# mLSTM gate products over 128 rows, expert weight in the softmax denominator, and all expert biases in one product

## The chip, the core and the metric

The kernel runs on one core of a Trainium2 chip. Five engines work side by side, each through its own queue in order: TensorE (matrix products; in the profile PE, its weight loads PEld), VectorE (DVE), ScalarE (ACT), GpSimd (POOL) and SyncE (SP, which here issues the DMAs). They wait for each other by semaphores. The metric is the time of one execution in device microseconds: before the change the median of three runs is 938.6 us, from 935.94 to 939.63.

## The reference

A block of two layers on x of 8 sequences by 256 tokens by 128 features, with a context of the same shape, each step added to x after a layer norm:

1. cross attention with 16 heads of 8 to the context,
2. a feed-forward layer of width 384 whose values are quantised to 16 bits and whose weights to 4,
3. an mLSTM cell with 8 heads of 16,
4. four attention experts, of which each token uses two.

The change touches 3 and 4. For each sequence and head of the mLSTM:

```python
log_D = cs[:, :, None] - cs[:, None, :] + ig[:, None, :]     # below the diagonal; else -inf
D_mat = exp(log_D - max_log_D)
C = (qh @ kh.T / 4) * D_mat
h = (C / (normalizer + EPS)) @ vh
```

and for the experts:

```python
for e in range(4):
    w_tok = where(member, probs[..., e], 0.0)                 # member: among the token's top two
    att = softmax(where(valid, q @ k.T * 0.5, -1e9))          # q, k, v with biases bq, bk, bv
    y = (att @ v) @ wo[e] + bo[e]
    out += w_tok * y
```

## The kernel before, in words

Five stages run one after another: preparation and the first attention (to about 180 us), the quantised layer (to 290), the mLSTM's preparation and its loop (290 to 437), a layer norm with the router (to 464), and the expert attention (to 939.6). In each stage every engine has its own list of instructions, written out by hand in one function per engine; nothing reorders them, and waits are counts of semaphores.

*mLSTM loop* (`mlstm`, L1589 on). The exponent log_D - max_log_D of a head is a product with few rows: the gate sums of the keys and the running maxima of the queries are each split into three bf16 parts; three rows of parts stand against ones, and ones against three rows, so that a product with 6 rows adds them (L1617 and L1619, from `a_rows` and `m_rows`, both in `gate_rows`). The causal mask is added to it by a product of 128 rows with the identity (L1618, L1621). For each of the 8 sequences (batches) the loop on TensorE (`step`) has four gate blocks of two heads (`exponents`), eight score products of one head each in two pieces (`scores`, L1630 and L1631), two groups of products with the values (`times_v`, L1643) and the transposes of the sequence before (`transposes`, L1653). ScalarE takes the exponential of a gate block (L1699) and copies the sums with the values (L1691). VectorE multiplies scores by exponentials (L1748) and, in between, normalises the sequence before in five pieces (`finish`, L1714 to L1740), with a power on GpSimd (L1771) ahead of the last of them. Buffers for gate blocks and scores are double. The rows come from HBM by DMA (L1597), one batch ahead. `gate_rows` is filled once, at the end of the quantised layer, by a ScalarE operation that writes ones to its 6 rows (L1289).

*Attention* (`attention`) serves both the first attention and the experts (`static_batches` is true for the first). A unit is one sequence in the first, and one sequence with one expert in the second (32 units; the middle 24 run in a loop of four units, with operands addressed by registers). A unit has eight slots on TensorE: in each slot four scores by key (L827), four scores by query for the maxima (L842) of the unit two ahead, and the values' products of the slot before (L865). Between them stand the single steps: transposes of the attention's output (`transpose_av`, L779, slot 2), transposes of the normalised output (`transpose_o`, L786, slot 3), the output product (`project_y`, L794 and L795, slot 4), the projections of v (L806, slot 5) and of q and k (L815, L816, slot 6) of later units. Each of them has the one bank `ps_pj`, so each waits for what empties it. VectorE reduces the maxima (L970), sixteen times a unit, and has two steps more: `normalise` (slot 3: the reciprocal of the softmax denominators, L988, and their product with the output, L990) and `combine` (slot 5: one operation for each of the two tiles of 128 tokens, y times the token's weight plus the sum so far, L1012). ScalarE takes the exponentials (L958) and copies; bv is added in the copy of the normalised output (L916), bo by a bf16 product of three rows with ones in the output product (L795), in two tiles, for each unit.

*Router* (`router`). In the fourth slot of the second of four starting steps it computes the token weights `wtok` (128 tokens by 16 tiles by 4 experts) and the expert mask.

## Time and profile before

| | |
|---|---|
| median of three runs | 938.6 us (935.94 to 939.63) |
| profiled execution | 941.42 us, span of its instructions 939.6 us |
| TensorE (PE) | 778.4 us busy, 83% of the span |
| VectorE (DVE) | 677.8 us, 72% |
| ScalarE (ACT) | 522.2 us, 56% |
| GpSimd (POOL) | 237.7 us, 25% |
| mean granted clock of TensorE | 0.841 of 2.4 GHz |
| chain that ended last | PE 36%, DVE 8%, issue 5%, ACT 3% |

The granted clock is the mean over a stretch; TensorE has two levels, 1.2 GHz (0.50) and 2.4 GHz (1.00). A matrix product's time in the trace holds its way through the array, so that successive products overlap; what a product costs in a dense row is the distance between two starts. In a line of the timeline stand start and duration in us, engine, line of the kernel, operation, what is written from what, shapes, the number of instructions merged, and in brackets the idle time of the engine ahead of it with what ended it.

### The profile page before, as it was taken

The numbers are of one execution on the slowest core, as the hardware profiler recorded it, in microseconds if no ns is written. First come the engines' busy times: TensorE is split into PE (matmuls) and PEld (weight loads), VectorE is DVE, ScalarE is ACT, GpSimd is POOL, SyncE is SP. The second block draws the span as 40 slices with busy tenths as digits, with TensorE's granted clock in tenths as the row PEclk, the third lists the DMA queues.
The fourth block names the chain that finished last, engine by engine and source line by source line (L and its number), as shares of the span: only waits on it lengthen the run. The fifth ranks groups of instructions, "written<-read, shape, count | busy, mean of one in ns | idle before, by whom it ended". The sixth has DMA issues, their size and how long they took to land.

```text
span 939.6 us, 20168 instructions
## 1 busy us (share of the span) xinstructions
PE 778.4 (83%) x7217; PEld 383.9 (41%) x7217; DVE 677.8 (72%) x1414; ACT 522.2 (56%) x647; POOL 237.7 (25%) x220
## 2 busy tenths in 40 slices
PE   3599999675055599994689999999999999999997
PEld 2234444332052255552334444444444444444443
DVE  7678884368978434446478888888888888888861
ACT  3217777636544122223217777777777777777775
POOL 3323334100001011124322332332332332232200
PEclk9659999868567555555579999999999999999999
DMA  6122210024001211000122222221212212222200
GB/s 175 37 67 69 56 53 3 1 51 84 0 1 37 71 32 37 4 1 1 46 60 69 63 63 56 65 59 54 72 54 58 69 52 58 69 58 56 74 3 6
DMA packets 89152, 45.65 MB, mean 49 GB/s; under 512 B 12744, under 2 KB 87048, under 8 KB 89098
## 3 DMA queue, kind: packets, MB, share of 16 engines
q1 hardware_dynamic: 89098, 44.93, 18.1%
q8 instruction: 34, 0.56, 0.2%
q14 instruction: 20, 0.16, 0.1%
HBM read 4.30 MB, written 1.84 MB: 7 GB/s over the span
## 4 chain that ended last, share of the span: by engine, by line
PE 36%; DVE 8%; issue 5%; ACT 3%; DVEq 0%; ACTq 0%
PE ps_av L865 12%; PE ps_sc L827 8%; DVE row_max L970 6%; PE ps_pj L794 3%; PE ps_mx L842 3%; PE ps_pj L815 2%; PE ps_pj L806 2%; ACT attn_av L909 2%; PE ps_pj L816 2%; PE ps_pj L786 1%; DVE attn_o L990 1%; PE ps_pj L795 1%; DVE rden L988 1%; PE ps_pj L779 1%; PE ps_pj L768 0%
## 5 line engine op out<-in xcount | busy, mean ns | idle before, releaser
L970 DVE TENSOR_REDUCE row_max<-ps_mx 128x2 f32<-128x512 f32 x640 | 407.3, 683 | 83.2 <-PE ps_mx L842 79.4
L958 ACT ACTIVATE prob<-ps_sc 128x1024 f32<-128x1024 f32 x320 | 327.8, 1024 | 148.5 <-PE ps_sc L827 147.0
L842 PE MATMUL ps_mx<-region 62*128 62x256 bf16 x1280 | 222.3, 283 | 13.3 <-DVE row_max L970 11.5
L865 PE MATMUL ps_av<-prob,v_aug 128*32 128x256 f32 x2560 | 204.5, 391 | 11.5 <-ACT attn_av L909 10.1
L827 PE MATMUL ps_sc<-region 64*128 64x256 bf16 x1280 | 204.0, 272 | 0.0
L827 PEld LDWEIGHTS ps_sc<-region 64*128 64x128 bf16 x1280 | 95.8, 94 | 136.1 <-issue 100.5
L1042 POOL TENSOR_TENSOR unit_work<-unit_work,zero_col 128x512 bf16<-128x512 f32 x40 | 41.6, 1040 | 367.4 <-ACT unit_work L939 367.4
L842 PEld LDWEIGHTS ps_mx<-region 62*128 62x128 bf16 x1280 | 86.1, 95 | 51.8 <-DVE row_max L970 42.5
L1748 DVE TENSOR_TENSOR region<-ps_mx,region 128x384 f32<-128x384 f32 x64 | 34.2, 549 | 64.7 <-PE ps_mx L1631 64.7
L865 PEld LDWEIGHTS ps_av<-prob,v_aug 128*32 128x32 f32 x2560 | 51.3, 108 | 70.5 <-issue 47.7
L1699 ACT ACTIVATE region<-ps_sc 128x768 f32<-128x768 f32 x32 | 25.9, 810 | 59.0 <-PE ps_sc L1621 59.0
L575 POOL TENSOR_TENSOR norm_rstd<-norm_rstd,minus_half 128x8 f32<-128x8 f32 x8 | 13.5, 1692 | 137.2 <-DVE norm_rstd L559 137.0
L1044 POOL TENSOR_TENSOR unit_work<-unit_work 128x512 f32<-128x512 f32 x40 | 47.3, 1182 | 3.1
L1048 POOL TENSOR_TENSOR unit_work<-unit_work 128x512 bf16<-128x512 f32 x40 | 46.7, 1168 | 3.1
L920 ACT ACTIVATE v_aug<-ps_pj 128x256 f32<-128x256 f32 x40 | 15.1, 379 | 52.6 <-PE ps_pj L806 52.6
L1046 POOL TENSOR_TENSOR unit_work<-unit_work,zero_col 128x512 bf16<-128x512 f32 x40 | 42.0, 1050 | 3.1
L794 PE MATMUL ps_pj<-wo_T,attn_oT 128*128 128x128 f32 x160 | 39.4, 328 | 1.1 <-ACT attn_oT L916 1.1
L988 DVE RECIPROCAL rden<-ps_pj 128x32 f32<-128x32 f32 x40 | 13.9, 348 | 32.1 <-PE ps_pj L779 32.1
L851 PE MATMUL ps_sc<-ident_b 64*128 64x256 bf16 x128 | 34.6, 372 | 0.0
L1123 PE MATMUL ps_pj<-ident,f_peaks 128*1 128x128 f32 x4 | 1.4, 348 | 38.2 <-DVE f_peaks L1360 16.6
L1012 DVE SCALAR_TENSOR_TENSOR x_normed<-ps_pj,w_tok,x_normed 128x128 f32 (+1 forms) x64 | 19.5, 347 | 17.9 <-PE ps_pj L795 17.5
L1617 PE MATMUL ps_sc<-region 6*128 6x256 bf16 x64 | 24.9, 389 | 7.6 <-DMA region<-mlstm_rows 7.6
(259 smaller groups left out, 1056.8 us busy)
## 6 DMA issues: line engine op xcount, KB each, us to landing
region<-unit_work SPq DMA_DIRECT2D x528, 64.0 KB, 2.0
prob<-unit_work SPq DMA_DIRECT2D x24, 64.0 KB, 2.4
v_aug<-unit_work SPq DMA_DIRECT2D x24, 64.0 KB, 2.3
region<-max_split SPq DMA_DIRECT2D x80, 8.0 KB
out<-x_normed SPq DMA_DIRECT2D x8, 128.0 KB, 1.8
mlstm_rows<-m_a_parts SPq DMA_DIRECT2D x1, 384.0 KB, 2.4
mlstm_rows<-m_m_parts SPq DMA_DIRECT2D x1, 384.0 KB, 2.3
region<-ctx_tok_T SPq DMA_DIRECT2D x24, 8.0 KB
```

What stands on the lines that cost most here:

```text
L794: pe.matmul(dst, t.oT[:, k * P:(k + 1) * P], t.wo[:, w, :], start=True, stop=False)
L827: mm = pe.matmul(t.ps_sc[:, s % 2, hl * S:(hl + 1) * S], t.ks[low:low + ROWS, columns(j, at + k * P, P)], t.qs[low:low + ROWS, columns(j, ...
L842: mm = pe.matmul(t.ps_mx[:, half % 2, hl * S:(hl + 1) * S], t.qs[low:low + MAX_ROW, columns(j2, at + qt * P, P)], t.ks[low:low + MAX_ROW, ...
L851: pe.matmul(t.ps_sc[:, s % 2, hl * S:(hl + 1) * S], t.ident_b[low:low + ROWS, :], t.ident_b[low:low + ROWS, :].unsqueeze(1).to_broadcast([ ...
L865: mm = pe.matmul(t.ps_av[hl * QUAD:(hl + 1) * QUAD, g // 2 * S:(g // 2 + 1) * S], v_aug, t.prob[:, s % 4, hl * S:(hl + 1) * S], start=(odd ...
L958: act.activation(t.prob[:, s % 4, :], t.ps_sc[:, s % 2, :], ACT.Exp).then_inc(prob, 1)
L970: v.tensor_reduce(t.mx[:, j % 2, o, 2 * pair:2 * pair + 2, qt], t.ps_mx[:, half % 2, :].rearrange("p (h k) -> p h k", h=2), AX_X, ALU.max) ...
L1042: pool.tensor_tensor(part(0), src, zeros, ALU.add).then_inc(split_1, 1)
L1044: pool.tensor_tensor(t.rest[:, :, :], src, part(0), ALU.subtract).then_inc(split_r, 1)
L1046: pool.tensor_tensor(part(1), t.rest[:, :, :], zeros, ALU.add).then_inc(split_2, 1)
L1048: pool.tensor_tensor(part(2), t.rest[:, :, :], part(1), ALU.subtract).then_inc(split_3, 1)
L1748: v.tensor_tensor(cmat[:, h, :], t.ps_mx[:, h % 2, 0:3 * P], dec[:, h // 2 % 2, h % 2, :], ALU.mult).then_inc(prod, 1)
```

## The change

Two separate edits.

*mLSTM.* `gate_rows` now has 128 rows. Its fill writes ones to the first 6 rows and zeros to the other 122, by a per-row bias that GpSimd makes at the start of the quantised layer. The gate products (L1617, L1619) then read 128 rows; what they compute is the same.

*Experts.* The token's weight is multiplied into the reciprocal of the softmax denominator (a new VectorE operation in `normalise`), so that the output product yields w y without biases, and `combine` is one addition over both tiles. The biases are left out of the copy (L916) and of the output product. Instead the sum over the experts of w (bv wo + bo) is added once for each sequence, with the first expert's output product: a float product of 64 rows (16 tiles by 4 experts) of transposed token weights with `bias_rows`, in which for each tile all rows but its own are zero. `bias_rows` is made ahead of the first unit: by eight products on TensorE and a transpose (`tensor_bias`), 17 ScalarE operations (`scalar_bias`), ten small GpSimd operations (`gpsimd_bias`) and one VectorE reduction. TensorE waits for these ahead of the first unit's products with the values.

```diff
-        t.gate_rows = t.region[0:2 * 3, TB2 // 2:TB2 // 2 + 2 * H2 * S].bitcast(BF16)
+        t.gate_rows = t.region[:, TB2 // 2:TB2 // 2 + 2 * H2 * S].bitcast(BF16)
...
                 words = t.gate_rows[:, :].bitcast(F32)
-                act.activation(words, t.zero[0:2 * 3, 0:1].to_broadcast(list(words.shape)), ACT.Copy, bias=BF16_ONES)
+                act.activation(words, t.zero[:, 0:1].to_broadcast(list(words.shape)), ACT.Identity,
+                               bias=t.row_fill[:, 0:1])
...
-                        pe.matmul(dst, t.oT[:, k * P:(k + 1) * P], t.wo[:, w, :], start=True, stop=False)
-                        mm = pe.matmul(dst, t.ones_b[:, :], t.bo[:, w, :], start=False, stop=True)
+                        biased = cfg.static_batches or w == 1
+                        mm = pe.matmul(dst, t.oT[:, k * P:(k + 1) * P], t.wo[:, w, :], start=True, stop=not biased)
...
+                        elif biased:
...
+                            mm = pe.matmul(dst, cfg.extra.w_T[:, :], rows, start=False, stop=True)
...
                     v.reciprocal(t.rden[:, :], out[:, :, HD1]).then_inc(o_norm, 1)
-                    wait_units(v, o_norm, 2, u - 1, 1)
+                    if not cfg.static_batches:
...
+                        v.tensor_tensor(rden, rden, w, ALU.mult).then_inc(o_norm, 1)
+                    wait_units(v, o_norm, NORM, u - 1, NORM - 1)
...
-                    for k in range(KT):
...
-                        v.scalar_tensor_tensor(acc, t.ps_pj[:, k * D:(k + 1) * D], w, acc, ALU.mult,
-                                               ALU.add).then_inc(combined, 1)
+                    v.tensor_tensor(acc, acc, t.ps_pj[:, 0:KT * D].rearrange("p (k d) -> p k d", k=KT),
+                                    ALU.add).then_inc(combined, 1)
...
+        def tensor_bias(pe):
+            pe.wait_ge(bias_in, 2 + 2 * E)
+            pe.wait_ge(v_done, 11)
+            for e in range(E):
+                pe.matmul(bias_ps, bias_col[:, e, :, :].rearrange("p n e -> p (n e)"), t.wo[:, 1 + e, :],
+                          start=(e == 0), stop=False)
+            for e in range(E):
+                mm = pe.matmul(bias_ps, bias_sel[:, e, :, :].rearrange("p n e -> p (n e)"), t.bo[:, 1 + e, :],
+                               start=False, stop=(e == E - 1))
...
+        def scalar_bias(act):
+            act.wait_ge(pe_done, 5)
+            act.activation(w_T[:, :], w_ps, ACT.Copy).then_inc(a_done, 1)
+            act.wait_ge(own_made, 1)
+            for n in range(NT):
+                act.activation(bias_rows[:, n, :], bias_ps, ACT.Identity, scale=own_tile[:, n:n + 1]).then_inc(a_done, 1)
```

On TensorE, around the output product of a unit in the expert loop (wo_T the output weights, attn_oT the transposed normalised output, v_aug the values), before:

```order
L827 MATMUL ps_sc<-region 128x256
L842 MATMUL ps_mx<-region 128x256 [waits e_max_red]
L794 MATMUL ps_pj<-wo_T,attn_oT 128x128 [waits e_oT_out]
L795 MATMUL ps_pj<-bo_parts,ones_b 128x128
L794 MATMUL ps_pj<-wo_T,attn_oT 128x128
L795 MATMUL ps_pj<-bo_parts,ones_b 128x128
L865 MATMUL ps_av<-prob,v_aug 32x256 [waits e_prob]
```

In the changed kernel the same place in the loop's unit of the first expert, where r_w_T are the transposed token weights and region holds `bias_rows`:

```order
L836 MATMUL ps_sc<-region 128x256
L851 MATMUL ps_mx<-region 128x256 [waits e_max_red]
L797 MATMUL ps_pj<-wo_T,attn_oT 128x128 [waits e_oT_out]
L804 ISA
L804 MATMUL ps_pj<-region,r_w_T 128x128
L797 MATMUL ps_pj<-wo_T,attn_oT 128x128
L804 ISA
L804 MATMUL ps_pj<-region,r_w_T 128x128
L876 MATMUL ps_av<-prob,v_aug 32x256 [waits e_prob]
```

The float product takes the bias product's place; ISA computes a register for the address. In the other three units of four nothing stands there but the two L797.

On VectorE, the normalise step of a unit in the loop and what follows it up to the combine step, before:

```order
L988 RECIPROCAL rden<-ps_pj 128x32 [waits e_o_T,e_av_T]
L990 TENSOR_TENSOR attn_o<-ps_pj,rden 128x256 [waits e_o_norm]
L970 TENSOR_REDUCE row_max<-ps_mx 128x2 [waits e_max_ps]
L236 REGISTER_ALU [waits e_y]
L1012 ISA [waits e_combined]
L1012 SCALAR_TENSOR_TENSOR x_normed<-ps_pj,w_tok,x_normed 128x128
L1012 ISA
L1012 SCALAR_TENSOR_TENSOR x_normed<-ps_pj,w_tok,x_normed 128x128
```

and in the changed kernel:

```order
L1006 RECIPROCAL rden<-ps_pj 128x32 [waits e_o_T,e_av_T]
L237 REGISTER_ALU
L1013 ISA [waits e_o_norm]
L1013 TENSOR_TENSOR rden<-rden,w_tok 128x32
L1015 TENSOR_TENSOR attn_o<-ps_pj,rden 128x256 [waits e_o_norm]
L988 TENSOR_REDUCE row_max<-ps_mx 128x2 [waits e_max_ps]
L1030 TENSOR_TENSOR x_normed<-x_normed,ps_pj 128x256 [waits e_combined,e_y]
```

An operation with a register of its own has come between the reciprocal and the product that the transposes wait for; the combine step is one operation instead of two.

## Rows read from the trace of the kernel before

**Rows 1.** The span in 40 slices: the clock granted to TensorE, in tenths.
```profile
PEclk9659999868567555555579999999999999999999
```

**Rows 2.** Busy time of each engine by stretch: stretch, length, busy (instructions), clock, DMA share, GB/s.
```profile
204.00:208.00 4.00, 4.00 (x11) 1.82 (x10) 2.99 (x5) 2.69 (x6) 0.00 (x0) 1.00 0.57 102
317.33:428.43 111.10, 110.51 (x772) 58.51 (x772) 48.48 (x153) 29.38 (x39) 16.40 (x24) 0.50 0.07 20
472.00:476.00 4.00, 4.00 (x22) 2.36 (x19) 2.82 (x5) 0.38 (x1) 0.00 (x0) 0.50 0.31 84
476.00:480.00 4.00, 3.13 (x29) 1.47 (x27) 2.85 (x6) 0.84 (x2) 2.19 (x2) 0.96 0.02 5
480.00:484.00 4.00, 2.69 (x26) 0.81 (x24) 3.90 (x8) 0.00 (x0) 2.20 (x2) 0.89 0.37 99
```

**Rows 3.** Timeline of TensorE, from a score product through a gate block to scores.
```profile
380.51 0.31 PE L1631 MATMUL ps_mx<-region,prob 128*128 128x128 bf16 x1
380.75 0.39 PE L1617 MATMUL ps_sc<-region 6*128 6x256 bf16 x1
...
381.08 0.29 PE L1618 MATMUL ps_sc<-causal_neg,ident_b 128*128 128x128 bf16 x1
...
382.56 0.42 PE L1630 MATMUL ps_mx<-region,v_aug 128*128 128x256 bf16 x1
382.56 0.15 PEld L1631 LDWEIGHTS ps_mx<-region,v_aug 128*128 128x128 bf16 x1
382.77 0.31 PE L1631 MATMUL ps_mx<-region,v_aug 128*128 128x128 bf16 x1
...
382.88 0.42 PE L1630 MATMUL ps_mx<-region,v_aug 128*128 128x256 bf16 x1
```

**Rows 4.** Timeline of TensorE: the transposes of two successive batches.
```profile
379.65 0.85 PE L1653 MATMUL ps_pj<-ident,attn_av 128*128 128x128 f32 x3
...
393.52 0.85 PE L1653 MATMUL ps_pj<-ident,attn_av 128*128 128x128 f32 x3
```

**Rows 5.** Timeline of ScalarE and VectorE in the same batch.
```profile
388.90 0.60 DVE L1740 TENSOR_SCALAR region<-region,m_agg,m_var 128x128 f32<-128x128 f32 x2 [0.32 <-POOL m_var L1771]
...
391.53 0.60 ACT L1691 ACTIVATE attn_av<-ps_av 128x512 f32<-128x512 f32 x1 [3.88 <-PE ps_av L1643]
...
392.02 0.81 ACT L1699 ACTIVATE region<-ps_sc 128x768 f32<-128x768 f32 x1
```

**Rows 6.** Timeline of TensorE in an expert unit: output product, then value projection.
```profile
608.54 0.49 PE L794 MATMUL ps_pj<-wo_T,attn_oT 128*128 128x128 f32 x2
608.96 0.22 PE L795 MATMUL ps_pj<-bo_parts,ones_b 3*128 3x128 bf16 x1
...
609.69 0.64 PE L865 MATMUL ps_av<-prob,v_aug 128*32 128x256 f32 x8
...
610.80 0.71 PE L806 MATMUL ps_pj<-wv_T,unit_work 128*128 128x128 f32 x4
611.45 0.64 PE L865 MATMUL ps_av<-prob,v_aug 128*32 128x256 f32 x8
```

**Rows 7.** Timeline of the next unit: the normalised output and its transposes.
```profile
620.54 0.42 DVE L990 TENSOR_TENSOR attn_o<-ps_pj,rden 128x256 f32<-128x256 f32 x1
...
621.02 0.20 PEld L786 LDWEIGHTS ps_pj<-ident,attn_o 128*128 128x128 f32 x2 [0.35 <-DVE attn_o L990]
```

**Rows 8.** Single lines: count, duration in ns (least, median, most), first and last start, shapes.
```profile
L1716 DVE TENSOR_TENSOR m_num<-ps_pj,m_num x8: 173/174/175, 339.3 to 432.6; 128x16 f32<-128x16 f32 x8
L1856 DVE TENSOR_TENSOR w_tok<-r_prob,r_member x1: 225/225/225, 459.9 to 459.9; 128x64 f32<-128x64 f32 x1
L1012 DVEq FUSED_REGOPS  x60: 46/71/110, 525.9 to 848.1; - x60
```

**Rows 9.** Timeline of VectorE in the unit of rows 7: the combine step.
```profile
624.12 0.61 DVE L1012 SCALAR_TENSOR_TENSOR x_normed<-ps_pj,w_tok,x_normed 128x128 f32 x2 [0.43 <-PE ps_pj L795]
```

**Rows 10.** Timeline of ScalarE ahead of the first expert unit.
```profile
486.98 0.38 ACT L920 ACTIVATE v_aug<-ps_pj 128x256 f32<-128x256 f32 x1 [9.36 <-PE ps_pj L806]
```

More of the change, by code:

```diff
@@ L683, in attention @@
     N = n_units
-    COMB = 1 if cfg.static_batches else KT
+    COMB = 1
+    NORM = 2 if cfg.static_batches else 3
     DMA_IN = 16 * (2 * NBLK + 1)
@@ L793, in project_y @@
                         dst = t.ps_pj[:, k * D:(k + 1) * D]
-                        pe.matmul(dst, t.oT[:, k * P:(k + 1) * P], t.wo[:, w, :], start=True, stop=False)
-                        mm = pe.matmul(dst, t.ones_b[:, :], t.bo[:, w, :], start=False, stop=True)
+                        biased = cfg.static_batches or w == 1
+                        mm = pe.matmul(dst, t.oT[:, k * P:(k + 1) * P], t.wo[:, w, :], start=True, stop=not biased)
+                        if cfg.static_batches:
+                            mm = pe.matmul(dst, t.ones_b[:, :], t.bo[:, w, :], start=False, stop=True)
+                        elif biased:
+                            n = u - 1
+                            tile = n // E * KT + k if isinstance(n, int) else n.group(0) * KT + k
+                            rows = cfg.extra.bias_rows[:, ds(tile, 1), :].rearrange("p o d -> p (o d)")
+                            mm = pe.matmul(dst, cfg.extra.w_T[:, :], rows, start=False, stop=True)
                     mm.then_inc(y, 1)
@@ L860, in times_v @@
                         wait_units(pe, av_out, 1, n)
+                        if isinstance(n, int) and n == 0 and not cfg.static_batches:
+                            pe.wait_ge(cfg.extra.a_done, cfg.extra.BIASES_MADE)
                     g, k = divmod(s, KT)
@@ L872, in step @@
                         cfg.extra.tensor(pe)
+                    if s == SLOTS // 2 and isinstance(u, int) and u == -1 and not cfg.static_batches:
+                        cfg.extra.tensor_bias(pe)
                     for n in range(GRP):
@@ L914, in copy_oT @@
                     wait_units(act, y, 1, u - 1)
-                    act.activation(t.oT[:, :], t.ps_pj[:, 0:S], ACT.Identity, bias=t.bv[:, w:w + 1]).then_inc(oT_out, 1)
+                    if cfg.static_batches:
+                        act.activation(t.oT[:, :], t.ps_pj[:, 0:S], ACT.Identity, bias=t.bv[:, w:w + 1]).then_inc(oT_out, 1)
+                    else:
+                        act.activation(t.oT[:, :], t.ps_pj[:, 0:S], ACT.Copy).then_inc(oT_out, 1)
                 def copy_v():
@@ L944, in step @@
                         cfg.extra.scalar(act)
+                    if s == SLOTS // 2 and isinstance(u, int) and u == -1 and not cfg.static_batches:
+                        cfg.extra.scalar_bias(act)
                     if s == 1 and unit_valid(u - 1):
@@ L1048, in step @@
                 pool.tensor_tensor(part(2), t.rest[:, :, :], part(1), ALU.subtract).then_inc(split_3, 1)
+            if not cfg.static_batches:
+                cfg.extra.gpsimd_bias(pool)
             steps(pool, step)
@@ L1808, in router @@
     bc = lambda x: x.unsqueeze(2).to_broadcast([P, NT, E])
-    acc_made = t.sem("r_acc")
     mask_ps = t.ps_av[0:B * E, 0:S]
-    logits_ps, logits_out = t.sem("r_logits_ps"), t.sem("r_logits_out")
+    TE = NT * E
+    bias_col = sb("r_bias_col", [P, E, NT, E])
+    bias_sel = sb("r_bias_sel", [3, E, NT, E], BF16)
+    own_tile = sb("r_own_tile", [TE, NT])
+    w_T = sb("r_w_T", [TE, P])
+    bias_rows = t.region[0:TE, NBUF * HS:NBUF * HS + NT * D].rearrange("p (n d) -> p n d", d=D)
+    bias_ps, w_ps = t.ps_av[0:TE, 0:D], t.ps_av[0:TE, S:S + P]
+    bias_in = t.sem("r_bias_in")
+    ACC_MADE, BIASES_MADE = 2, 4 + NT
+    own_made = t.sem("r_own_made")
     QTOK = TOK // GRP
@@ L1831, in vector, with gpsimd_bias @@
         @staticmethod
+        def gpsimd_bias(pool):
+            pool.memset(bias_col[:, :, :, :], 0.0).then_inc(bias_in, 1)
+            pool.memset(bias_sel[:, :, :, :], 0.0).then_inc(bias_in, 1)
+            pool.wait_ge(bias_in, 2)
+            for e in range(E):
+                pool.tensor_copy(bias_col[:, e, :, e], t.bv[:, 1 + e:2 + e].to_broadcast([P, NT])).then_inc(bias_in, 1)
+                pool.memset(bias_sel[:, e, :, e], 1.0).then_inc(bias_in, 1)
+        @staticmethod
+        def tensor_bias(pe):
[4 more added lines that the diff above has]
+                          start=(e == 0), stop=False)
+            for e in range(E):
+                mm = pe.matmul(bias_ps, bias_sel[:, e, :, :].rearrange("p n e -> p (n e)"), t.bo[:, 1 + e, :],
+                               start=False, stop=(e == E - 1))
+            mm.then_inc(pe_done, 1)
+            pe.transpose(w_ps, t.wtok[:, :, :].rearrange("p n e -> p (n e)"), t.ident[:, :]).then_inc(pe_done, 1)
+        @staticmethod
+        def scalar_bias(act):
[4 more added lines that the diff above has]
+                act.activation(bias_rows[:, n, :], bias_ps, ACT.Identity, scale=own_tile[:, n:n + 1]).then_inc(a_done, 1)
+        @staticmethod
         def vector(v):
+            v.tensor_reduce(own_tile[:, :], t.ident[0:TE, 0:TE].rearrange("p (n e) -> p n e", e=E), AX_X, ALU.add
+                            ).then_inc(own_made, 1)
             logits = t.ps_av[:, :].rearrange("p (n j r) -> p j n r", j=GRP, r=QUAD)[:, :, :, 0:E]
             largest = one[:, :].rearrange("p (j n) -> p j n", j=GRP)
-            v.wait_ge(pe_done, 1)
+            v.wait_ge(pe_done, 2)
             v.tensor_reduce(largest, logits, AX_X, ALU.max).then_inc(v_done, 1)
```

46 lines of the change are left out of this document (25 added, 21 removed).

## The prediction

> **What bounds the kernel now.** I read four views in this order. The 40 slices come first: the reader is to see in the row PEclk that TensorE's granted clock is at 5 tenths from the 14th slice to the 20th [rows 1]. Each slice is 23.5 us, so this is 305 to 470 us, with the mLSTM loop in it. Second, the busy times by stretch: from the first to the last gate product (317.33 to 428.43 us, eight batches in 111.1 us) TensorE is busy for 110.5 us at a granted clock of 0.50, which is 1.2 GHz; VectorE is busy for 48.5, ScalarE for 29.4 [rows 2]. So TensorE alone bounds this stage, and at the lower of its two levels. Third, the timeline of one batch, for what TensorE does in that time. Fourth, the timeline of one unit of the expert stage (500 to 940 us; from the 22nd slice on PEclk reads 9 [rows 1]), where TensorE is again the fullest engine, for the project, normalise and combine steps.
>
> In one batch TensorE runs four gate blocks, each of eight products (6 rows by 256 columns, 128 by 128, 6 by 128, 128 by 128, for two heads: 1280 columns), and eight score pairs. A gate block lasts from 380.75 to 382.56, 1.81 us; the six-row product starts at 380.75, the next at 381.08, so 256 columns take 0.33 us. The score products show what the same clock does without exposed loads: 256 columns from 382.56 to 382.77 (0.21 us) and 128 from 382.77 to 382.88 (0.11 us), while the weight load of the second starts at 382.56, under the first product [rows 3]. In the gate block every load comes after the product before it. The two differ in one thing: score products all have 128 rows, gate products alternate between 6 and 128. A batch repeats every 393.52 - 379.65 = 13.87 us (the transposes of two successive batches) [rows 4].
>
> **The change, part 1: gate products over 128 rows.** Nothing is added to TensorE's queue; the operands grow. If loads now hide as among the score products, a block costs 1280 columns at 0.83 ns (0.21 us for 256) = 1.07 us: 0.74 less, four times a batch. Two of the four blocks follow scores directly; there the change of rows shows as 0.24 us from 380.51 to 380.75 where 0.11 would do [rows 3], 0.13 less, twice. Together 3.2 us a batch: 13.87 becomes 10.65 at the low clock.
>
> A rule speaks against this. The Trainium skill ("TensorE: Matmul & The Clock Gate", section "The mechanism") says that a weight load overlaps a running product only when their row groups differ; by it loads of 128 rows would stay exposed behind products of 128 rows, and the block would keep its 1.81 us. The load at 382.56 under a 128-row product contradicts it [rows 3].
>
> Then the clock. It rose to 1.00 after unbroken products of 128 rows in the quantised layer (204 to 208 us, never idle), and at 476 us, right after a value projection and a query/key projection of 128 rows between the stacked products of 64 and 62 rows (472 to 476 at 0.50, 476 to 480 at 0.96); it never rose in 111 us of mLSTM products whose rows alternate [rows 2]. With 128 rows in every gate product and no loads between them, the stage looks like the stretches after which it rose. So I take the rise, within the first batch.
>
> At 2.4 GHz TensorE needs about half of 10.65 us and no longer bounds. Next is VectorE: 48.5 us in eight batches, 6.06 each [rows 2]. To it come two waits that the low clock hides. One is the chain after a batch's last value products: the copy of their sums, 0.60 us, and the exponential queued behind it on ScalarE, which starts 0.49 us after and takes 0.81 [rows 5], 1.3 us in which VectorE has only two products of half a microsecond left, so some 0.6 us of wait. The other is GpSimd's power before the normalisation: 0.32 us [rows 5]. With about 0.8 us for the starts of some twenty dependent operations (an estimate: 0.04 us each) the batch comes to 7.8 us. Bounds: 6.06 (no wait at all) and 9.3 (each wait twice over, and TensorE's own queue in between). Gain: 8 x (13.87 - 7.8) = 48.6 us, less about 1.4 us for five microseconds at the low clock at the start, so **-47 us** (-35 to -61). The fill of 128 rows instead of 6 is still one ScalarE operation over 4096 columns, and beside it VectorE and TensorE finish the quantised layer: nothing, and were it twice as long, the mLSTM's normalisation would cover it.
>
> **Part 2: the expert stage, 32 units.** *Output product.* Now it takes 608.54 to 609.69, 1.15 us: twice a product (0.42 us, 608.54 to 608.96) and a three-row bias product. The value projection is the same two products without biases and takes 610.80 to 611.45, 0.65 us [rows 6]. So 24 units save 0.5 us each, **-12 us**; TensorE is in order and the next value products find their operands ready. The cover that could fail is the combine: VectorE's two operations take 0.61 us, late by 0.43 us of waiting for the bias product [rows 9]; one operation of 0.42 us (the shape of attn_o, [rows 7]) ends before the next projection needs the bank. Where it didn't, -8. In the 8 units of the first expert a float product of 64 rows takes the place of the three-row one: 0.42 us (as a float product of 128 rows) instead of 0.15, twice, **+4.2 us** (0 if it costs what the three rows cost, +6.4 with the 0.13 us of changed rows at each).
>
> *Denominator.* The chain is reciprocal, product at 620.54 for 0.42 us, transposes on TensorE at 621.02, whose weight load has waited 0.35 us for VectorE [rows 7]. So TensorE already waits in every unit, and what is put between reciprocal and product lengthens that wait one for one: behind the waiting transposes stand the value products, the next scores and the output product. The new operation (128 x 32) lies between rows of 174 ns (128 x 16) and 225 ns (128 x 64), say 0.20 us; in the loop it has a register operation behind its wait, 0.07 us, and a gap of 0.03 [rows 8]: 0.30 us x 32 = **+9.6 us**. Bounds: 0 (VectorE's reductions give it back), and 0.55 us x 32 = +17.6, if it starts as late after its wait as the combine does now.
>
> *Ahead of the first unit.* TensorE gets four float products, four three-row ones and a transpose: 4 x 0.42 + 5 x 0.15 = 2.4 us [rows 6]. ScalarE gets 17 copies of 64 x 128; the row of 128 x 256 is 0.38 us [rows 10], so at most 6.5 us, and about 4.6 at 0.27 each. They stand ahead of the copy of v, which now follows its projection at once (at 486.98 [rows 10]); TensorE's own 2.4 us cover half of them and the projection comes 2.4 us later anyway. I take **+2.5 us** (0 to +6.5). GpSimd's ten small operations lie in its wait for the first projection, VectorE's column sum in its wait for the router: nothing, and 1 us at worst, as the first unit's splits would start late by what is left over.
>
> **Sum.** -47 - 12 + 4.2 + 9.6 + 2.5 = -42.7 us. The profiled execution took 941.4 us (span 939.6 and 1.8 around it); 941.4 - 42.7 = 898.7. It lies 2.8 us above the median of 938.6, so on that scale **896 us**.
>
> **Rivals.**
> - *The clock falls back.* Once TensorE waits for VectorE it has pauses, and in a stretch with pauses the clock did fall. If half the batches run at the low clock the mean is (7.8 + 10.65) / 2 = 9.2 us, gain 8 x 4.65 - 1.4 = 35.8: 907 us. For it: from 476 to 480 TensorE is busy for 3.13 of 4 us, from 480 to 484 for 2.69, and before 484 the high clock is gone again (0.89) [rows 2]. Against: a fall brings back the dense state in which it rises.
> - *Loads hide, clock stays.* 8 x 3.2 = 25.8 us gained: 938.6 - 25.8 + 4.3 = 917 us. For it: 111 us without a pause were not enough until now [rows 2]. The Trainium skill (same page, section "What's actually happening") has continued activity release the throttle and idleness close it; by that rule the stage should have been at full clock all along, the rows could change nothing, and only this rival's gain is left. The 0.50 at 110.5 us busy of 111.1 contradicts it.
> - *No effect of the rows*: loads stay exposed and the clock stays, 938.6 + 4.3 = 943 us.
> - *Slower: the denominator's wait.* The place is the transposes of the normalised output. At 0.55 us a unit the expert stage loses 17.6 + 4.2 + 2.5 - 12 = 12.3 us; it decides once mLSTM gains less than that, and with no gain there gives 951 us. For it: the wait exists in each unit [rows 7].
>
> **Chances.** Forecast 0.81 (884 to 908: from a batch of 7.2 us with the expert stage at -3 to one of 8.7 with +9); falls back 0.07; clock stays 0.06; no effect 0.03; slower 0.03. The range of 882 to 916 leaves out the last two, most of the third and the edges of the first. Faster by over 0.5% (4.7 us, about what a measurement here tells from none) holds the first three: 0.94; within 0.5% the fourth: 0.03; slower 0.03.
>
> **What would show it.** Gate products every 0.05 to 0.11 us with no load between them; PEclk at 9 in the mLSTM slices; batches of 7 to 9 us, with VectorE busy for over 6 of them and TensorE waiting for its products. In the expert stage: output products of 0.65 us in three units of four, about 1.7 in the fourth, and a wait of the transposes for attn_o near 0.65 us instead of 0.35. The forecast is wrong if the gate block keeps its 1.81 us, if PEclk stays at 5, or if a batch needs over 9.5 us at the high clock.

## The result, and the profile after

The changed kernel takes 893.25 us (median of four runs, 893.02 to 895.19) against 939.12 us for the kernel before in the same runs (935.94 to 942.08): a ratio of 0.9517, 95% interval 0.9482 to 0.9551. The forecast was 896 us in a range of 882 to 916. The profiled execution took 893.02 us, its span is 890.9 us, and the mean granted clock rose from 0.841 to 0.889. TensorE is busy for 715.8 us (778.4 before), VectorE for 673.1 (677.8).

*The mLSTM loop.* First the clock row of the 40 slices, which answers to [rows 1]; a slice is now 22.3 us:

```profile
PEclk9559999959558579955899999999999999999999
```

The 15th to the 17th slice (312 to 379 us), in which the mLSTM loop now lies, read 7, 9 and 9 where its slices read 5. Then the busy times from the first gate product to the start of VectorE's last product (the stretch of [rows 2] ends at the same place, at 428.43), of the part after the rise of the clock, and of one batch in it (columns as in [rows 2]):

```profile
315.71:375.64 59.93, 53.17 (x772) 39.17 (x772) 46.12 (x152) 28.61 (x39) 16.41 (x24) 0.95 0.15 37
322.00:376.00 54.00, 46.88 (x724) 33.83 (x712) 43.98 (x149) 25.56 (x36) 16.64 (x25) 1.00 0.13 34
341.07:348.48 7.41, 6.55 (x102) 4.77 (x101) 6.16 (x21) 3.62 (x6) 2.73 (x5) 1.00 0.26 66
```

The same 772 products that took 111.10 us now take 59.93. TensorE is no longer full (46.88 of 54.00 us), and the clock stays at 1.00 all the same, to 375.8 us, past the last gate product. With the ends of the last instructions the loop went from 111.7 to 60.5 us: 51.2 us less. The timeline of TensorE shows both causes, first a gate block before the rise of the clock, then one after it:

```profile
317.26 0.42 PE L1641 MATMUL ps_sc<-region 128*128 128x256 bf16 x1
317.48 0.31 PE L1642 MATMUL ps_sc<-causal_neg,ident_b 128*128 128x128 bf16 x1
317.58 0.31 PE L1643 MATMUL ps_sc<-region 128*128 128x128 bf16 x1
...
317.80 0.42 PE L1654 MATMUL ps_mx<-region,prob 128*128 128x256 bf16 x1
...
322.40 0.28 PE L1641 MATMUL ps_sc<-region 128*128 128x256 bf16 x1
...
322.97 0.27 PE L1654 MATMUL ps_mx<-region,v_aug 128*128 128x256 bf16 x1
```

At 1.2 GHz half a block (one head) takes 317.80 - 317.26 = 0.54 us where it took 0.9 [rows 3]: 256 columns now take 0.22 us and 128 take 0.11, as among the scores, so the loads are hidden. The clock rises at 321.1 us, 5.4 us after the first gate product; a whole block then takes 322.97 - 322.40 = 0.57 us (1.81 before). The batch is read at the transposes, which answer to [rows 4]:

```profile
333.66 0.65 PE L1677 MATMUL ps_pj<-ident,attn_av 128*128 128x128 f32 x4
...
341.07 0.66 PE L1677 MATMUL ps_pj<-ident,attn_av 128*128 128x128 f32 x4
```

A batch takes 7.41 us. Before, it took 14.08 and not 13.87: the two rows of [rows 4] do not begin with the same product, since the first of them starts with the second of four transposes. The whole group of the earlier batch is

```profile
379.44 1.06 PE L1653 MATMUL ps_pj<-ident,attn_av 128*128 128x128 f32 x4
```

and 393.52 is the first of its four, 14.08 us later. VectorE now sets the batch: it is busy for 6.16 of 7.41 us, it waits in two places, and TensorE's scores wait for its products. The two waits in its timeline, then the steps of ScalarE behind the second, then one of TensorE's waits:

```profile
339.48 0.60 DVE L1764 TENSOR_SCALAR region<-region,m_agg,m_var 128x128 f32<-128x128 f32 x2 [0.32 <-POOL m_var L1795]
...
341.81 1.02 DVE L1772 TENSOR_TENSOR region<-ps_mx,region 128x384 f32<-128x384 f32 x2 [0.80 <-PE ps_mx L1655]
```

```profile
340.42 0.60 ACT L1715 ACTIVATE attn_av<-ps_av 128x512 f32<-128x512 f32 x1 [2.30 <-PE ps_av L1667]
340.92 0.81 ACT L1723 ACTIVATE region<-ps_sc 128x768 f32<-128x768 f32 x1
```

```profile
339.22 0.28 PE L1654 MATMUL ps_mx<-region,prob 128*128 128x256 bf16 x1 [0.53 <-DVE region L1772]
```

They are the two that the prediction named: the power on GpSimd (0.32 us) and the stretch with the copy of the sums and the exponential behind it (0.80 us, where 0.6 was reckoned). The row of the second wait names a score product, but the scores of that head are through at 341.18 us (the product starts at 340.96 and takes 0.22); the exponential ends at 341.73, just ahead of the 341.81 at which VectorE starts.

*The expert stage.* A unit of the loop took 14.00 us from transposes to transposes. Now three of four take 13.83 to 13.86 and the one with the first expert 14.89. The reciprocal ahead of the product of [rows 7], then the normalise and combine steps on VectorE after the change, and the weight load of the transposes that wait for them, which answer to [rows 7] and [rows 9]:

```profile
620.17 0.34 DVE L988 RECIPROCAL rden<-ps_pj 128x32 f32<-128x32 f32 x1
```

```profile
599.39 0.35 DVE L1006 RECIPROCAL rden<-ps_pj 128x32 f32<-128x32 f32 x1
599.88 0.19 DVE L1013 TENSOR_TENSOR rden<-rden,w_tok 128x32 f32<-128x32 f32 x1
600.11 0.42 DVE L1015 TENSOR_TENSOR attn_o<-ps_pj,rden 128x256 f32<-128x256 f32 x1
...
603.17 0.41 DVE L1030 TENSOR_TENSOR x_normed<-x_normed,ps_pj 128x256 f32 x1
```

```profile
600.58 0.20 PEld L788 LDWEIGHTS ps_pj<-ident,attn_o 128*128 128x128 f32 x2 [0.69 <-DVE attn_o L1015]
```

From the start of the reciprocal to the start of the product it took 0.37 us (620.17 to 620.54), now 0.72: the weight costs 0.35 us, and the wait of the load went from 0.35 to 0.69. The output product on TensorE, in a unit of the first expert and in a later unit without the bias product, answers to [rows 6]:

```profile
573.39 0.49 PE L797 MATMUL ps_pj<-wo_T,attn_oT 128*128 128x128 f32 x2
573.81 0.48 PE L804 MATMUL ps_pj<-region,r_w_T 64*128 x2
...
576.17 0.71 PE L815 MATMUL ps_pj<-wv_T,unit_work 128*128 128x128 f32 x4
...
602.10 0.71 PE L797 MATMUL ps_pj<-wo_T,attn_oT 128*128 128x128 f32 x4
602.75 0.64 PE L876 MATMUL ps_av<-prob,v_aug 128*32 128x256 f32 x8
...
603.86 0.71 PE L815 MATMUL ps_pj<-wv_T,unit_work 128*128 128x128 f32 x4
```

Without biases it is 0.65 us instead of 1.15; from there to the value projection (L815) it is 1.76 us, 0.50 less than before (2.26). The combine (0.41 us from 603.17) ends before the projection. With the float product of 64 rows the same way is 2.78 us, 0.52 more than before. In four units: 4 x 0.35 - 3 x 0.50 + 0.52 = +0.42; measured 56.41 against 56.00. From the mLSTM's last addition to the first transposes of the expert stage it was 71.23 us and is 74.08: 2.85 us for the preparation of the biases. ScalarE, and TensorE behind it:

```profile
433.04 4.14 ACT L1892 ACTIVATE region<-ps_av,r_own_tile 64x128 f32<-64x128 f32 x16
```

```profile
437.50 1.22 PE L824 MATMUL ps_pj<-unit_work,wq_T 128*128 128x256 f32 x2 [1.16 <-ACT v_aug L936]
```

The 16 copies take 0.26 us each, the copy of v stands behind them, and the projection of q and k waits 1.16 us for it.

### The profile page after: what moved, and what is told of

It reads as the page before. It is cut to its first block, busy times and chain, and to the rows that moved or that the text cites. A ratio compares the mean times of both kernels' runs of the same rounds, so it can differ in the third digit from the quotient of the medians.

```text
span 890.9 us, 20191 instructions
## 1 busy us (share of the span) xinstructions
PE 715.8 (80%) x7198; PEld 363.1 (41%) x7198; DVE 673.1 (76%) x1415; ACT 522.6 (59%) x664; POOL 239.3 (27%) x232
## 4 chain that ended last, share of the span: by engine, by line
PE 36%; DVE 10%; issue 5%; ACT 3%; DVEq 1%; ACTq 0%
PE ps_av L876 13%; PE ps_sc L836 8%; DVE row_max L988 6%; PE ps_mx L851 3%; PE ps_pj L824 3%; PE ps_pj L797 3%; PE ps_pj L815 2%; ACT attn_av L922 2%; PE ps_pj L825 2%; PE ps_pj L788 2%; DVE attn_o L1015 1%; DVE rden L1006 1%; PE ps_pj L804 1%; DVE rden L1013 1%; PE ps_pj L770 1%
## 5 line engine op out<-in xcount | busy, mean ns | idle before, releaser
L851 PE MATMUL ps_mx<-region 62*128 62x256 bf16 x1280 | 221.6, 282 | 13.3 <-DVE row_max L988 11.5
L1723 ACT ACTIVATE region<-ps_sc 128x768 f32<-128x768 f32 x32 | 25.2, 811 | 20.6 <-PE ps_sc L1645 17.1
L797 PE MATMUL ps_pj<-wo_T,attn_oT 128*128 128x128 f32 x160 | 33.2, 315 | 1.0 <-ACT attn_oT L930 0.6
L953 ACT ACTIVATE unit_work<-ps_pj,bq_col 128x256 f32<-128x256 f32 x40 | 18.9, 473 | 22.6 <-PE ps_pj L825 20.8
L788 PE MATMUL ps_pj<-ident,attn_o 128*128 128x128 f32 x80 | 17.5, 301 | 13.5 <-DVE attn_o L1015 13.3
```

What stands on the lines that cost most here:

```text
L788: mm = pe.transpose(t.ps_pj[:, k * P:(k + 1) * P], t.o[:, k, :], t.ident[:, :])
L797: mm = pe.matmul(dst, t.oT[:, k * P:(k + 1) * P], t.wo[:, w, :], start=True, stop=not biased)
L851: mm = pe.matmul(t.ps_mx[:, half % 2, hl * S:(hl + 1) * S], t.qs[low:low + MAX_ROW, columns(j2, at + qt * P, P)], t.ks[low:low + MAX_ROW, ...
```

## The experiments

**The two parts by themselves.** `rows_only` is the kernel before with the 128 rows alone; `experts_only` is the changed kernel with 6 rows.

```diff
 # experts_only, against the changed kernel
-        t.gate_rows = t.region[:, TB2 // 2:TB2 // 2 + 2 * H2 * S].bitcast(BF16)
+        t.gate_rows = t.region[0:2 * 3, TB2 // 2:TB2 // 2 + 2 * H2 * S].bitcast(BF16)
```

Expected of `rows_only`: 

> The kernel before with the 128 rows of the gate products alone; the expert stage is as before. Theory (the mLSTM loop alone gives the gain, the expert part costs some 4 us): the loop from first gate product to last product of VectorE takes 60.5 us as in the changed kernel instead of 111.7, so 939.1 - 51 = 888 us, about 5 us below the changed kernel. Rival 1 (the two parts help each other, for instance because the clock of the later stages hangs on the mLSTM): over 893 us. Rival 2 (the expert part is neutral and the mLSTM gives 46): 893 us.

Expected of `experts_only`: 

> The changed kernel with the gate products back on 6 rows; the experts as changed. Theory: the mLSTM loop is back at 111.7 us and a granted clock of 0.50, and the expert stage costs what its terms in the trace sum to: 32 x 0.35 for the weight in the denominator - 24 x 0.50 for the output products without biases + 8 x 0.52 for the first expert's + 2.85 ahead of the first unit, less about 0.7 at the end = +5.5: 943 to 945 us. Rival (the edits of the experts are hidden on their own and the 5 us come from another place): 939 us.

Measured: `rows_only` 889.41 us, ratio 0.9444 (0.9426 to 0.9463), loop 60.5 us; `experts_only` 944.62 us, ratio 1.0034 (1.0022 to 1.0046), loop 111.7 us; the kernel before 941.43 us beside both. So the mLSTM part gains 52.0 us, and the expert part loses 3.2: all of the gain is in the first part, and the second is a small loss on its own. Both rivals of `rows_only` fall, and so does the one of `experts_only`, although +3.2 is less than the +5.5 of its sum, which had already taken off 0.7 us for the last units. In the traces the stage from the mLSTM's last addition to the end is 4.0 us longer than before (505.8 against 501.8), and 4.3 longer in the changed kernel than in `rows_only` (505.9 against 501.6); ahead of the loop the profiled execution of `experts_only` happens to be 1.2 us shorter than that of the kernel before.

**The terms of the expert part.** `no_weight` and `no_bias` each take one thing out.

```diff
 # no_weight
                     v.reciprocal(t.rden[:, :], out[:, :, HD1]).then_inc(o_norm, 1)
-                        v.tensor_tensor(rden, rden, w, ALU.mult).then_inc(o_norm, 1)
 # no_bias
-                        biased = cfg.static_batches or w == 1
+                        biased = cfg.static_batches
...
-                        cfg.extra.tensor_bias(pe)
...
-                        cfg.extra.scalar_bias(act)
```

Expected of `no_weight`: 

> The changed kernel without the product of the token's weight with the reciprocal (so the experts are summed with weight 1: this part of the computation is left out). Theory: the transposes of the normalised output wait 0.35 us less in each of 32 units, 11.2 us: 882 us; a unit of 13.83 becomes 13.48. Rival (VectorE's reductions give it back, the next wait for a maximum is later by as much): 893 us, units of 13.83.

Expected of `no_bias`: 

> The changed kernel without the biases bv and bo of the experts: no float product of 64 rows in the first expert's unit and no preparation of bias_rows (this part of the computation is left out). Theory: the first expert's unit becomes as long as the others (14.89 to 13.85, 8 x 1.03 = 8.2 us) and the 2.85 us ahead of the first unit go: 882 us. Rival (the preparation lies in waits anyway): 885 us; rival (the next value projection then waits for the combine step instead): the first expert's unit keeps 14.2 or more, 886 us or more.

Measured: `no_weight`, which leaves the token's weight out, 883.49 us, units of 13.49 us (14.51 with the first expert). The load of the transposes:

```profile
554.77 0.20 PEld L788 LDWEIGHTS ps_pj<-ident,attn_o 128*128 128x128 f32 x2 [0.36 <-DVE attn_o L1008]
```

The wait is back at 0.36 us, and what it lost stays gained: 0.34 us a unit, 9.8 us in all, as the last units save less. `no_bias`, which leaves the experts' biases out, 883.01 us: all units in the loop 13.82 to 13.86 us, the way ahead of the first transposes 71.54 us instead of 74.08. So the biases cost 10.2 us in this form: 1.03 us in each of eight units (of which 0.50 are what any unit with a bias product had before) and 2.5 ahead.

**The weight where it costs nothing.** `w_combine` has the weight in the combine again (two operations); the first expert's bias product goes to the free half of its bank and is added by one more VectorE operation.

```diff
+                            mm = pe.matmul(t.ps_pj[:, (KT + k) * D:(KT + k + 1) * D], cfg.extra.w_T[:, :], rows,
+                                           start=True, stop=True)
...
+                        v.scalar_tensor_tensor(acc, t.ps_pj[:, k * D:(k + 1) * D], w, acc, ALU.mult,
+                                               ALU.add).then_inc(combined, 1)
```

Expected: 

> The changed kernel with the weight back in the combine step (two operations per unit, as before), the reciprocal as before, and the first expert's bias product in the free half of its bank, added there by one more operation of VectorE. Theory (the weight costs 0.35 us in the wait of the transposes and nothing in the combine, which is covered): units of 13.49 to 13.6 us, 893.2 - 11 = 882 us, plus up to 3 us where the value projection waits for the longer combine: 882 to 885. Rival (the combine is no longer covered, since the output product ends 0.5 us earlier): 0.3 us a unit are lost again, 891 us or more.

Measured: 888.38 us, ratio 0.9433 (0.9413 to 0.9453), 4.9 us under the changed kernel. Three of four units take 13.50 to 13.60 us, so the longer combine costs 0.1 us at most; the first expert's takes 14.96, against 14.51 in `no_weight`. VectorE and TensorE there:

```profile
518.73 0.42 DVE L1028 TENSOR_TENSOR x_normed<-x_normed,ps_pj 128x256 f32 x1 [0.85 <-PE ps_pj L805]
519.30 0.61 DVE L1042 SCALAR_TENSOR_TENSOR x_normed<-ps_pj,w_tok,x_normed 128x128 f32 x2
```

```profile
519.96 0.71 PE L817 MATMUL ps_pj<-wv_T,unit_work 128*128 128x128 f32 x4 [0.38 <-DVE x_normed L1042]
```

The theory held for 24 units. In the eight others the addition and the combine together reach past the next value projection, which waits 0.38 us: 3.6 us of the expected gain went there, and the expected time of 882 to 885 us was missed.

**Rows or loads: 64 rows, and 6 rows in pairs.**

```diff
 # rows_64
-                        pe.matmul(bank[:, 0:S], a_rows[:, at:at + P], m_rows[:, at:at + S], start=True, stop=False)
+                        pe.matmul(bank[:, 0:S], a_rows[0:64, at:at + P], m_rows[0:64, at:at + S], start=True, stop=False)
 # rows_grouped: R = 6
+                    for r, q in ((0, S), (P, P)):
+                        for hl in range(2):
+                            pe.matmul(bank(hl)[:, r:r + q], a_rows[0:R, at:at + P], m_rows[0:R, at:at + q],
+                                      start=True, stop=False)
+                        for hl in range(2):
+                            mm = pe.matmul(bank(hl)[:, r:r + P], t.ident_b[:, :], t.causal[:, :], start=False, stop=True)
```

In `rows_grouped` the second pair is written to columns 128 to 255 of its bank instead of 256 to 383, so two of the three blocks of gates are not the reference's; number, size and order of the products are as described.

Expected of `rows_64`: 

> The changed kernel with 64 rows in the gate products instead of 128 (64 zeros fewer; the causal products keep 128). Theory A (a load hides behind a product of the same rows alone): the gate block keeps 1.81 us at the low clock, the clock stays at 0.50 and the loop at 111 us: 943 to 945 us. Theory B (6 rows were just too few, and half of the array is enough): block 1.07 us at the low clock, clock rises, 893 us. Mixed (loads exposed, but the clock rises since more rows work): block at 1.81 us first, then 1.00 and 7.4 to 7.8 us a batch: 895 to 900 us.

Expected of `rows_grouped`: 

> The changed kernel with 6 rows in the gate products, but written in pairs: the 6-row products of both heads, then their two causal products of 128 rows, so that the rows change half as often (4 instead of 8 times in a block). Theory A (a change of rows exposes a load, products of equal rows hide it, few as they are): the gate block shrinks from 1.81 us by some 4 x 0.1 to 1.4 us at the low clock, a batch from 13.87 to about 12.2; if the clock stays at 0.50, 944.6 - 13 = 931 us, and if half the changes are few enough for it to rise, below 905 us. Theory B (a load is exposed wherever one of the two products has few rows): block of 1.81 us, 944 us.

Measured: `rows_64` 944.51 us, `rows_grouped` 930.14 us (before: 941.26 and 941.35). Half a gate block of the first, then a whole one of the second:

```profile
380.83 0.39 PE L1641 MATMUL ps_sc<-region 64*128 64x256 bf16 x1
381.15 0.29 PE L1642 MATMUL ps_sc<-causal_neg,ident_b 128*128 128x128 bf16 x1
381.37 0.29 PE L1643 MATMUL ps_sc<-region 64*128 64x128 bf16 x1
...
381.67 0.42 PE L1654 MATMUL ps_mx<-region,v_aug 128*128 128x256 bf16 x1
```

```profile
383.32 0.60 PE L1643 MATMUL ps_sc<-region 6*128 6x256 bf16 x2
383.86 0.39 PE L1646 MATMUL ps_sc<-causal_neg,ident_b 128*128 128x128 bf16 x2
384.18 0.39 PE L1643 MATMUL ps_sc<-region 6*128 6x128 bf16 x2
384.50 0.39 PE L1646 MATMUL ps_sc<-causal_neg,ident_b 128*128 128x128 bf16 x2
384.69 0.42 PE L1655 MATMUL ps_mx<-region,v_aug 128*128 128x256 bf16 x1
```

64 rows are no better than 6: a 128-column product takes 0.22 us, the whole block (379.84 to 381.67) 1.83, a batch 14.19. With 6 rows in pairs the block falls to 1.37 us and the batch to 12.32. So it is the change of rows from one product to the next that exposes a load; between equal rows it hides, even where they are only 6: two such products of 256 columns take 0.54 us (383.32 to 383.86), and not twice the 0.32 or 0.33 of one between other rows. The clock stayed at 0.50 to the end of both loops. Theory A held in both. The Trainium skill ("TensorE: Matmul & The Clock Gate", section "Step-by-step: what each phase is for") has loads pulled ahead of running products where they go to a background weight buffer; the pairs of equal rows, 0.44 us shorter, agree with it. Why a load at a change of rows does not hide in the same way, no run shows. The rule of the Trainium skill (same page, section "The mechanism") that a load overlaps a running product only when their row groups differ is contradicted here by the products of equal rows, which hide it.

**Clock or loads: 128 rows in some batches alone.** Four kernels choose the rows by batch (R rows in both gate products; each was executed twice, and the two times agree within 1.2 us):

```diff
+                    R = P if b < B // 2 else 2 * 3      # rows_switch
+                    R = P if b == 0 else 2 * 3          # rows_kick
+                    R = P if b < 2 else 2 * 3           # rows_kick2
+                    R = 2 * 3 if b < 2 else P           # rows_late
```

Expected of `rows_switch`: 

> The changed kernel, whose gate products read 128 rows in the first four batches and 6 rows in the last four (the same values). When the change of rows comes, the granted clock is 1.00 and the batch is bound by VectorE at 7.41 us. Theory A (the loads that 6 rows expose also let the clock fall, so that both effects belong together): the clock falls to 0.50 within a batch or two, the last four batches go back towards 13.87 us, up to 4 x 6.5 = 26 us more: 905 to 919 us. Theory B (only the rise of the clock needs dense rows, it holds afterwards): at 2.4 GHz a batch on 6 rows asks for some 13.87 / 2 = 6.9 us of TensorE, less than VectorE's 7.41: 893 to 896 us, and the exposed loads by themselves cost nothing.

Expected of `rows_kick`: 

> The changed kernel with 128 rows in the gate products of the first batch alone, 6 rows in the seven others. Theory (dense rows are needed for the rise of the clock, not to hold it; on 6 rows at 2.4 GHz a batch takes 8.88 us, as measured in the kernel with 128 rows in the first half): 7 x 1.48 us and about 2 us at the end more than the changed kernel: 904 to 907 us, granted clock 1.00 from the first batch to the end of the loop. Rival (four batches on 6 rows were just too few for a fall): the clock falls in the fifth to seventh batch and the time lies above 912 us.

Expected of `rows_kick2`: 

> The changed kernel with 128 rows in the gate products of the first two batches, 6 rows in the six others. With 128 rows in four batches the clock held on 6 rows to the end of the loop (901 us), with 128 rows in one it fell 12 us after the change to 6 (933 us). Theory A (it is the longer dense stretch that lets it hold): held at 1.00, 6 x 1.48 + 2 us more than the changed kernel: 903 to 905 us. Theory B (on 6 rows it falls after some 12 us wherever these begin, and the four batches had another reason): about 1.3 batches at 8.9 us and 4.7 at 13.9: 924 to 928 us. In between: held over some batches only, 906 to 922 us.

Expected of `rows_late`: 

> The changed kernel with 6 rows in the gate products of the first two batches and 128 rows in the six others. Theory (it is the unbroken products of 128 rows that let the clock rise, not the place at the start of the loop): 0.50 and 13.87 us in the first two batches, the rise to 1.00 some 5 us after the first block of 128 rows, 7.41 us a batch from then on: 893.2 + 2 x 6.5 = 905 to 907 us. Rival (the rise came from what goes before the loop, such as the load on the DMA queues or the products ahead): it stays at 0.50, batches of 10.65 us by hidden loads alone: 919 us or more.

Measured: `rows_switch` 901.12 us, `rows_kick` 932.95, `rows_kick2` 924.97, `rows_late` 903.04. In `rows_switch` the clock held at 1.00 from the first gate product on 6 rows (346.16 us) to the last (380.4), 34 us. The busy times in that stretch, and half a gate block in it:

```profile
350.00:382.00 32.00, 32.00 (x373) 19.76 (x362) 22.84 (x74) 14.12 (x19) 10.23 (x15) 1.00 0.02 5
```

```profile
362.12 0.28 PE L1642 MATMUL ps_sc<-region 6*128 6x256 bf16 x1
362.33 0.23 PE L1643 MATMUL ps_sc<-causal_neg,ident_b 128*128 128x128 bf16 x1
362.50 0.23 PE L1644 MATMUL ps_sc<-region 6*128 6x128 bf16 x1
362.65 0.23 PE L1646 MATMUL ps_sc<-causal_neg,ident_b 128*128 128x128 bf16 x1
362.72 0.27 PE L1655 MATMUL ps_mx<-region,v_aug 128*128 128x256 bf16 x1
```

TensorE is full, and a batch takes 8.88 us (transposes at 360.73 and 369.61). This separates the two effects: of the 14.08 - 7.41 = 6.67 us of a batch, 5.20 are the clock (14.08 to 8.88 on 6 rows) and 1.47 the hidden loads at 2.4 GHz, taken in this order. Of the expectation's two theories, B had the clock right and the loads wrong: they are not free, since at 2.4 GHz an exposed load costs nearly as much as at 1.2 (below), and half of a slow batch was the wrong estimate.

That the clock holds on 6 rows once it has risen did not stand. In `rows_kick` and `rows_kick2` it rose at 320.5 and 320.8 and fell again 12 us after the first product on 6 rows (321.70 to 334.1, and 329.39 to 341.3), to stay at 0.50 to the end of the loop. It fell with TensorE never idle, as this row of `rows_kick` shows:

```profile
322.00:334.00 12.00, 12.00 (x123) 7.27 (x123) 6.93 (x22) 4.54 (x6) 0.71 (x1) 1.00 0.22 55
```

So the theory of `rows_kick` falls, its rival had the fall too late, and theory B of `rows_kick2` stands in its time, but none tells why the four batches of `rows_switch` held. The 12 us behind the first product on 6 rows are hardly to be told apart in `rows_kick2`, which fell at their end, and in `rows_switch`, which held (in this order):

```profile
329.39:341.27 11.88, 11.88 (x124) 7.18 (x121) 8.99 (x32) 4.54 (x6) 3.08 (x5) 1.00 0.23 58
346.16:358.00 11.84, 11.84 (x124) 7.14 (x120) 8.94 (x32) 4.54 (x6) 3.02 (x5) 1.00 0.15 37
```

What differs is the DMA share (0.23, and 0.22 in `rows_kick`, against 0.15, and 0.02 from 350 us on), the place in the loop, and the time at 1.00 ahead of the change (8.6 us, and 1.2 in `rows_kick`, against 22.7). Which of them decides, if any, was not tried. `rows_late` lies 2 us under its 905 to 907: the clock rose at 340.7 us, about half a microsecond after its first 128-row gate product (340.17) and not 5. Its rival falls, since the clock rose in the middle of the loop. What the chip needs for the rise is thus not settled by these runs. What holds in all kernels of this study: on 128 rows in every gate product it rose within the first batch and held past the last gate product; on 6 or 64 rows in every batch, in pairs or not, it never rose in the loop.

**The same remedy at another place.** `bo_128` leaves the experts as they were before (weight in the combine, bv in the copy, bo in each output product) and only pads the bias product to 128 rows with zeros, on top of `rows_only`.

```diff
-        t.bo = sb("bo_parts", [3, 1 + E, D], BF16)
+        t.bo = sb("bo_parts", [P, 1 + E, D], BF16)
-        t.ones_b = sb("ones_b", [3, P], BF16)
+        t.ones_b = sb("ones_b", [P, P], BF16)
+                v.memset(t.bo[:, :, :], 0.0).then_inc(bo_split, 1)
```

Expected: 

> The kernel before with the 128 rows of the gate products, and the same done to its bias product in the output product: bo and the ones have 128 rows, zeros below the three; weight and bv as before. Theory (what makes the bias product cost 0.25 us apiece is the load that the change between 128 and 3 rows exposes; with equal rows it costs its 128 columns, 0.05 us): 0.4 us for each of 32 units and 8 of the first attention, 889.4 - 16 = 873 to 877 us. Rival 1 (the load of a bf16 operand does not hide behind a float product, or the product costs what it costs): 889 us. Rival 2 (TensorE then waits for the combine step instead): 880 to 889 us.

Measured: 876.15 us, within the 873 to 877 of its theory, ratio 0.9307 (0.9291 to 0.9322): the fastest kernel here, 13.3 us under `rows_only` and 17.1 under the changed kernel. Its output product:

```profile
564.60 0.49 PE L796 MATMUL ps_pj<-wo_T,attn_oT 128*128 128x128 f32 x2
564.92 0.22 PE L797 MATMUL ps_pj<-bo_parts,ones_b 128*128 128x128 bf16 x1
564.98 0.44 PE L796 MATMUL ps_pj<-wo_T,attn_oT 128*128 128x128 f32 x2
565.26 0.22 PE L797 MATMUL ps_pj<-bo_parts,ones_b 128*128 128x128 bf16 x1
565.41 0.64 PE L867 MATMUL ps_av<-prob,v_aug 128*32 128x256 f32 x8
```

0.81 us instead of 1.15 [rows 6], and a unit takes 13.66 instead of 14.00 us: 0.34 us where 0.4 was reckoned, in 40 units 13.6. The bias product was dear for its change of rows; padded, it costs 0.16 us a unit more than none at all, less than the ways round it.

## Why the prediction came out as it did

- *The gate block.* Predicted 1.07 us at the low clock by hidden loads; measured 1.07 (two heads of 0.54). The reason given, equal rows, is what `rows_grouped` and `rows_64` show. That a batch would be 10.65 us at the low clock no run shows, since on 128 rows no whole batch ran there.
- *The rise of the clock.* Predicted within the first batch, some 5 us at the low clock; measured 5.4 us. It held with pauses of TensorE, so the rival by which it falls back did not come. The forecast had one cause for both effects; `rows_switch` shows that they can be had apart, and on what the rise depends stays open.
- *The batch at 2.4 GHz: the step that was mis-sized.* Predicted 7.8 us, measured 7.41; the loop gained 51.2 us instead of 47. That VectorE and its two named waits bind is right. The term that failed is the 0.8 us for the starts of some twenty dependent operations: of the 7.41 us VectorE is busy for 6.16 (6.06 reckoned) and waits for 1.12 (0.92 reckoned), so that 0.13 us are left for it. The gain was also reckoned from a batch of 13.87 us, which is 14.08; over eight batches that alone is 1.7 us.
- *Output product without biases* and *the first expert's float product*: predicted 24 x -0.50 and 8 x +0.53; measured 24 x -0.50 and 8 x +0.52.
- *The denominator.* Predicted 0.30 us a unit, 9.6 us; measured 0.35 by the trace (the operation starts 0.14 us after the reciprocal, not 0.03 plus 0.07), and 9.8 us by the run without it, as the last units save less. It lengthened the wait one for one, as said (0.35 to 0.69 us).
- *Ahead of the first unit.* Predicted +2.5 us; measured 2.85 by the trace, 2.5 by `no_bias`, through the named cover that fails (the copy of v behind ScalarE's 16 copies, 0.26 us each).
- *The sum.* Predicted -42.7 us; the medians differ by 45.9. The expert part came to +3.2 by the medians (`experts_only`) and to +4.0 and +4.3 by its stage in the traces, where +4.3 was forecast. That it comes so close is in part luck: the terms as measured in the loop add up to +6.2 (32 x 0.35 - 24 x 0.50 + 8 x 0.52 + 2.85), and the last units with what follows them are shorter by the rest, which the forecast did not reckon with. The error is in the mLSTM term. That 896 lies within 3 us of the result owes something to the base of 938.6, too: thirteen later executions of the kernel before have a median of 941.43. 1.6 us of the difference between the two profiled executions lie ahead of the loop, in stages that the change does not touch; the first gate product starts anywhere from 315.0 to 317.8 us in kernels that share them.

What the prediction did not weigh: the second edit as a whole is a loss, and the first edit's own reason could have been applied to the three-row bias product that [rows 6] shows.

## What to carry to other kernels

A matrix product with few rows between products of 128 costs more than its columns: look for weight loads that start only when the product ahead is through, and pad the few rows with zeros, or put products of equal rows side by side. A second operation on a chain for which TensorE already waits costs its full latency in every unit, even at 0.19 us of work; the same factor in a step that is covered costs almost nothing. Before an operand is rearranged to save a small product, price that product in its cheapest form first.

## What the runs showed of the hardware

- An exposed load hardly scales with the clock. A 128-column product on 6 rows among 128 takes 0.21 to 0.22 us at 1.2 GHz, 0.11 more than the hidden one; at 2.4 GHz 0.16 us, 0.10 more than 0.055 to 0.06.
- 64 rows against 128 expose the load just as 6 do (block of 1.83 us).
- The granted clock fell to 0.50 after a stretch in which TensorE was busy for 12.00 of 12.00 us, and in another kernel it held at 1.00 for 34 us of the same products. The Trainium skill ("TensorE: Matmul & The Clock Gate", section "What's actually happening") ties the fall to idleness; the row of `rows_kick` contradicts that as far as busy time in the trace stands for activity. It also covers exposed loads: a product's record runs past the start of the next (380.75 + 0.39 us against 381.08 [rows 3]).
